# A perceiver layer on one core: four context chunks instead of six, and the first two expert slots fed in another order

## What was changed

Three things change. The context has four chunks, three of 384 columns and one of 450, so a batch has 29 units in place of 37; the raw buffer of a chunk now takes the memory of its low part, so a load waits for the last unit of the chunk before it in that buffer. VectorE's and GpSimd's splits of a chunk stand at the end of their work for a pair. In the experts, the first slot's rows are loaded one step earlier and waited for before the next w1 load, the first two w2 loads stand at the slot's start, the scatter of the slips is spread over the splits of w2, and the tables for overflowing rows are made after the first slot's splits. The second slot's rows are turned into three banks, as the first slot's were, in place of one.

```diff
-CW = 256
-CHUNKS = 6
+CW = 384
+CHUNKS = 4
 CHUNK_W = [CW] * (CHUNKS - 1) + [LC2 - CW * (CHUNKS - 1)]
-BEHIND = ["VKK", "VV", "VKK", "VV", "VKK", "VV", "VKV", "VVK"]
+BEHIND = ["VV", "V", "VV", "V", "VV", "V", "VV", "VV"]
...
-        ctx_raw = [sb(f"ctx_raw{i}", [P, DT * CHUNK_MAX]) for i in range(2)]
...
+            at, shape = -(-nc.sbuf_base // 32) * 32, [P, DT * CHUNK_W[CHUNKS - 2 + i]]
+            ctx_lo.append(mem.enter_context(nc.sbuf_tensor(f"ctx_lo{i}", shape, F32R, align_bytes=32)))
+            ctx_raw.append(nc.alloc_sbuf_tensor_at(f"ctx_raw{i}", shape, F32, offset=at))
...
             def load_ctx(b, c):
-                n = CHUNKS * b + c
-                if positive(n - 1):
-                    sp.wait_ge(ctx_lo_done, n - 1)
+                if c >= 2 or positive(b):
+                    freed, at = (b, c - 2) if c >= 2 else (b - 1, c - 2 + CHUNKS)
+                    lasts = START_LAST_OF_CHUNK if isinstance(freed, int) and freed == 0 else LAST_OF_CHUNK
+                    sp.wait_ge(kv_done, NU * freed + lasts[at] + 1)
...
         def _(pool):            # GpSimd, per pair
+                    pool.wait_ge(v_lo_done, n + 1)
+                    split_k(*later(b, par, p, 2), chunks)
                     for b_of, c in splits_at(b, p, kv):
-                        split_ctx(b_of, c, ks)
+                        split_ctx(b_of, c, n + 3)
                         chunks = chunks + 1
-                    if two_on:
-                        pool.wait_ge(v_lo_done, n + 1)
-                        split_k(*two_on, chunks)
...
         def _(dve):             # VectorE, per pair
                     rest(n, 0, kv)
-                    for b_of, c in splits_at(b, p, kv):
-                        split_ctx(b_of, c)
                     rest(n, 1, kv)
...
                         split_k(*two_on)
+                    for b_of, c in splits_at(b, p, kv):
+                        split_ctx(b_of, c)
...
+        SLIPS_BEFORE = [range(0, TT - 2), range(TT - 2, TT - 1), range(TT - 1, TT), ()]
+        def early(s):
+            return isinstance(s, int) and s <= 1
         def turned_rows(s, r):
-            return first_turned[r] if isinstance(s, int) and s == 0 else ps_r
+            return first_turned[r] if early(s) else ps_r
...
-                    if u == AHEAD and is_first(s):
+                    if u == 1 and is_first(s):
                         sp.wait_ge(dispatched, 16 * 2 * TT)
                         sp.wait_ge(tables_done, 2)
                         load_rows(0)
+                        sp.wait_ge(rows_loaded, 16)
-                    if u == IT // 2 and not last:
+                    if u == IT // 2 + (1 if is_first(s) else 0) and not last:
                         load_rows(s + 1)
...
             def slot(s, par, last, width):      # GpSimd
                 for c in range(NW2):
+                    if is_first(s):
+                        store_slips(SLIPS_BEFORE[c])
                     pool.wait_ge(w2_hi_done, NW2 * s + c + 1)
...
             def slot(s, par, last, width):      # ScalarE
                 first = is_first(s)
+                if first:
+                    e = act.value_load(slot_expert[0:1, bass.ds(0, 1)], min_val=0, max_val=E - 1)
+                    for c in range(2):
+                        load_w2(0, e, c)
...
-                    if u % WC == WC - 1 and u // WC + 1 < NW2:
+                    if u % WC == WC - 1 and u // WC + 1 < NW2 and not (first and u // WC == 0):
                         load_w2(s, e, u // WC + 1)
...
             slot_tables()                       # VectorE
-            for u in range(AHEAD):
-                split_w1(0, u)
             combine_weights()
+            split_w1(0, 0)
             for r in range(RB):
                 rest_rows(0, 0, r)
+            for u in range(1, AHEAD):
+                split_w1(0, u)
+            overflow_rows()
...
             def turn_rows(s, r):                # TensorE
-                if positive(RB * s + r) and not is_first(s):
+                if not early(s):
                     pe.wait_ge(rows_lo_done, RB * s + r)
```

More of the change, by code:

```diff
@@ L33 @@
 LC2 = LC + 1
-CW = 256
-CHUNKS = 6
+CW = 384
+CHUNKS = 4
 CHUNK_W = [CW] * (CHUNKS - 1) + [LC2 - CW * (CHUNKS - 1)]
-CHUNK_MAX = CHUNK_W[-1]
 TAIL = LC - (JT - 1) * P
@@ L115 @@
 START = [unit for c in range(CHUNKS - 1)
-         for unit in [("K", c, g) for g in range(DT)] + [("V", c, j) for j in range(2 * c, 2 * c + 2)]]
+         for unit in [("K", c, g) for g in range(DT)] + [("V", c, j) for j in range(CW // P * c, CW // P * (c + 1))]]
 LAST = CHUNKS - 1
-START += [("K", LAST, 0), ("V", LAST, JT - 3), ("K", LAST, 1), ("V", LAST, JT - 2), ("K", LAST, 2),
-          ("V", LAST, JT - 1), ("K", LAST, 3)]
+START += [unit for g in range(DT) for unit in (("K", LAST, g), ("V", LAST, JT - DT + g))]
 START_LAST_OF_CHUNK = [max(n for n, u in enumerate(START) if u[1] == c) for c in range(CHUNKS)]
@@ L204, in cross_attention @@
         wv_lo = sb("wv_lo", [P, DT, D], F32R)
-        ctx_raw = [sb(f"ctx_raw{i}", [P, DT * CHUNK_MAX]) for i in range(2)]
-        ctx_hi = [sb(f"ctx_hi{i}", [P, DT * CHUNK_MAX], F32R) for i in range(2)]
-        ctx_lo = [sb(f"ctx_lo{i}", [P, DT * CHUNK_MAX], F32R) for i in range(2)]
+        ctx_hi = [sb(f"ctx_hi{i}", [P, DT * CHUNK_W[CHUNKS - 2 + i]], F32R) for i in range(2)]
+        ctx_lo, ctx_raw = [], []
+        for i in range(2):
+            at, shape = -(-nc.sbuf_base // 32) * 32, [P, DT * CHUNK_W[CHUNKS - 2 + i]]
+            ctx_lo.append(mem.enter_context(nc.sbuf_tensor(f"ctx_lo{i}", shape, F32R, align_bytes=32)))
+            ctx_raw.append(nc.alloc_sbuf_tensor_at(f"ctx_raw{i}", shape, F32, offset=at))
         k_t, v = [sb("k_t0", [P, DT, LC2])], [sb("v0", [P, JT, D])]
-        assert nc.sbuf_base - shared.base >= shared.free_early
+        short = shared.free_early - (nc.sbuf_base - shared.base)
+        if short > 0:
+            sb("pad", [P, -(-short // 4)])
         k_t.append(sb("k_t1", [P, DT, LC2]))
@@ L351, in splits_at @@
                     found.append((b + 1, c + 2) if c + 2 < CHUNKS else (b + 2, c + 2 - CHUNKS))
-                if kv and free_at == PAIRS and p == 0 and not (isinstance(b, int) and b == 0):
+                if kv and free_at == PAIRS and p == 0:
                     found.append((b + 1, c + 2 - CHUNKS))
@@ L474, in _ @@
             load_q(0, 1)
-            load_ctx(1, 1)
             over_batches(sp, batch, last_batch)
@@ L504, in batch @@
             def batch(b, par, kv):
-                chunks = CHUNKS * (b + 1) + (2 if isinstance(b, int) and b == 0 else 1)
+                chunks = CHUNKS * (b + 1) + 1
                 for p in range(PAIRS):
                     n = PAIRS * b + p
-                    two_on = later(b, par, p, 2)
-                    ks = n + 2 if later(b, par, p, 1) else PAIRS * B
                     pool.wait_ge(v_hi_done, n + 1)
-                    pool.wait_ge(k_lo_done, ks)
+                    pool.wait_ge(k_lo_done, n + 2)
+                    pool.wait_ge(ctx_lo_done, chunks)
                     nc.gpsimd.tensor_tensor(v_parts[:, :, 1, :], v[par][:, :, 64 * p:64 * p + 64],
                                             v_parts[:, :, 0, :].bitcast(F32), ALU.subtract).then_inc(v_lo_done, 1)
+                    pool.wait_ge(v_lo_done, n + 1)
+                    split_k(*later(b, par, p, 2), chunks)
                     for b_of, c in splits_at(b, p, kv):
-                        split_ctx(b_of, c, ks)
+                        split_ctx(b_of, c, n + 3)
                         chunks = chunks + 1
-                    if two_on:
-                        pool.wait_ge(v_lo_done, n + 1)
-                        split_k(*two_on, chunks)
             def last_batch(b, par):
@@ L562, in _ @@
             pool.wait_ge(zeroed, 5)
[L563 to L567, removed]
+            for c in range(1, CHUNKS):
+                split_ctx(0, c, 0)
+            split_k(0, 0, 0, CHUNKS)
+            split_ctx(1, 0, 1)
+            split_k(0, 0, 1, CHUNKS + 1)
             over_batches(pool, batch, last_batch)
@@ L796, in _ @@
             split_ctx(0, 2)
+            dve.wait_ge(bias_loaded, 48)
             split_ctx(0, 3)
-            dve.wait_ge(bias_loaded, 48)
             for n in range(NQ):
-                if QUERY_FROM + n == START_LAST_OF_CHUNK[2] + 1:
-                    split_ctx(0, 4)
                 rest_of_query(n)
-            split_ctx(0, 5)
             dve.wait_ge(zeroed, 5)
@@ L809, in _ @@
             invert(0, 0, 0, 0)
-            split_ctx(1, 1)
             over_batches(dve, batch, last_batch)
@@ L1387, in load_rows @@
                 if positive(s):
-                    sp.wait_ge(tables_done, 5)
+                    sp.wait_ge(tables_done, 2 if isinstance(s, int) and s < E - 1 else 5)
                     sp.wait_ge(rows_turned, s * RB)
@@ L1458, in add_rows, with store_slips @@
```

(25 more changed lines are left out.)

## The program it belongs to

```python
def cross(query, context):                       # query 16x64x512, context 16x1601x512
    q, kv = query @ Wq + bq, context @ Wkv + bkv # kv holds keys and values
    attn = softmax(einsum('bhid,bhjd->bhij', q, k) * HEAD_DIM ** -0.5)
    return einsum('bhij,bhjd->bhid', attn, v).reshape(B, LQ, 512) @ Wout + bout
def experts(x):                                  # x 1024x512, w1 8x2048x512, w2 8x512x1024
    topk_w, sel = top_k(softmax(x @ router_w.T), 2)
    combine = (one_hot(sel, 8) * topk_w[..., None]).sum(axis=1)
    h = einsum('td,eid->tei', x, w1)
    y = h[..., INTER:] * silu(h[..., :INTER])
    return einsum('tei,ehi,te->th', y, w2, combine)
x = x + cross(layernorm(x), ctx_1024)
x = x + linear_attention(layernorm(x))
x = x + experts(layernorm(x))
```

## The kernel as it stood

| what | before |
|---|---|
| median of 3 runs | 2385.21 us (2383.18 to 2385.27) |
| the profiled execution's own time | 2383.86 us |
| its span | 2382.1 us |
| TensorE busy, share of the span | 2284.0 us, 96% |
| VectorE, ScalarE, GpSimd busy | 1252.4, 1083.6, 1127.8 us |
| mean granted TensorE clock | 0.982 |
| from 220 to 1600 us (batch loop): TensorE busy, clock | 1370.43 of 1380 us, 1.00 |
| from 2000 to 2050 us (experts begin): TensorE busy, clock, DMA share | 25.30 of 50 us, 0.74, 0.75 |
| from 2050 to 2080 us: TensorE busy, clock | 28.09 of 30 us, 0.87 |
| context loads, from issue to landing | 512 KB 3.8 us, 644 KB 4.9 us |

### One profiled run, no edit

The page is one execution under the profiler, slowest core; times in us unless marked ns, Lnnn a source line. Parts: engine busy times, 40 slices in busy tenths (PEclk is TensorE's granted clock), DMA queues, the critical chain, the costliest instruction groups (busy, mean ns, idle before and its releaser), DMA issues. The chain is left out here.

```text
span 2382.1 us, 41063 instructions
## 1 busy us (share of the span) xinstructions
PE 2284.0 (96%) x14457; PEld 2020.0 (85%) x14457; DVE 1252.4 (53%) x2143; ACT 1083.6 (45%) x1865; POOL 1127.8 (47%) x488
## 2 busy tenths in 40 slices
PE   8999999999999999999999999999997995899996
PEld 6798989898988989898989889898975785888885
DVE  3155455555555554555555555545567456566652
ACT  3254545444444545444545445454445322455443
POOL 1255555555555555555555555555564202434324
PEclk9999999999999999999999999999998997899998
DMA  4312121112121221112121212111130113656543
GB/s 153 109 45 54 48 50 43 51 46 64 30 72 35 65 50 53 50 43 51 47 63 30 71 36 65 49 53 50 43 113 22 36 46 129 198 180 194 182 147 82
DMA packets 146081, 175.50 MB, mean 74 GB/s; under 512 B 82112, under 2 KB 105536, under 8 KB 145856
## 3 DMA queue, kind: packets, MB, share of 16 engines
q1 hardware_dynamic: 136960, 147.11, 20.8%
q10 hardware_dynamic: 4608, 16.78, 2.3%
q0 software_dynamic: 4288, 8.67, 1.7%
HBM read 134.85 MB, written 37.65 MB: 72 GB/s over the span
## 5 line engine op out<-in xcount | busy, mean ns | idle before, releaser
L500 POOL TENSOR_TENSOR k_parts<-k_t,k_parts 64x1602 fp32r<-64x1602 f32 x128 | 426.1, 3329 | 446.7 <-DVE k_parts L592 446.6
L968 PE MATMUL ps_kv<-ctx_hi,wk_hi 128*128 128x256 f32 (+1 forms) x1536 | 461.2, 300 | 9.5 <-DVE ctx_lo L789 9.5
L968 PE MATMUL ps_kv<-ctx_hi,wk_lo 128*128 128x256 f32 (+1 forms) x1536 | 440.7, 287 | 0.0
L656 DVE TENSOR_TENSOR probs_t<-ps_pt,probs_t 128x512 fp32r<-128x512 f32 x376 | 208.0, 553 | 440.2 <-ACT probs_t L838 437.8
L968 PE MATMUL ps_kv<-ctx_lo,wk_hi 128*128 128x256 f32 (+1 forms) x1536 | 439.0, 286 | 0.0
L514 POOL TENSOR_TENSOR v_parts<-v,v_parts 128x832 fp32r<-128x832 f32 x120 | 267.3, 2227 | 321.2 <-ACT v_parts L856 320.0
L968 PE MATMUL ps_kv<-wv_hi,ctx_hi 128*128 128x512 f32 (+1 forms) x832 | 343.1, 412 | 1.9 <-DVE wv_lo L759 1.9
L968 PE MATMUL ps_kv<-wv_hi,ctx_lo 128*128 128x512 f32 (+1 forms) x832 | 327.6, 394 | 0.0
L968 PE MATMUL ps_kv<-wv_lo,ctx_hi 128*128 128x512 f32 (+1 forms) x832 | 327.4, 393 | 0.0
L826 ACT ACTIVATE k_t<-ps_kv,bk_sb 128x256 f32<-128x256 f32 (+1 forms) x384 | 186.0, 484 | 310.4 <-PE ps_kv L968 306.2
L968 PEld LDWEIGHTS ps_kv<-ctx_hi,wk_hi 128*128 128x128 f32 x1536 | 291.7, 190 | 12.4 <-issue 10.7
(11 more groups left out here) (315 smaller groups left out, 3889.5 us busy)
## 6 DMA issues: line engine op xcount, KB each, us to landing
ctx_raw<-ctx_dram SPq DMA_DIRECT2D x81, 512.0 KB, 3.8
w_raw<-w_dram SPq DMA_DIRECT2D x64, 512.0 KB, 4.1
rows_in<-zeros SPq DMA_DIRECT2D x150, 128.0 KB, 3.5
w_raw<-w_dram ACTq DMA_DIRECT2D x32, 512.0 KB, 4.1
ctx_raw<-ctx_dram SPq DMA_DIRECT2D x16, 644.0 KB, 4.9
q_blocks<-q_parts SPq DMA_DIRECT2D x256, 32.0 KB, 1.9
rows<-rows_in SPq DMA_DIRECT2D x8, 768.0 KB, 4.7
q_parts<-probs_t SPq DMA_DIRECT2D x16, 256.0 KB, 2.0
```

The lines of the kernel that those rows point to most:

```text
L500: nc.gpsimd.tensor_tensor(k_parts[64 - 64 * s:128 - 64 * s, :], k_t[par][64 * s:64 * s + 64, g, :], k_parts[64 * s:64 * s + 64, :].bitcast ...
L656: nc.vector.tensor_tensor(probs_t[0:m, j:j + k, 1, :], ps_turned[kv][g][0:m, 0:k, :], probs_t[0:m, j:j + k, 0, :].bitcast(F32), ALU.subtra ...
L968: last = nc.tensor.matmul(o, still, moving, start=(k == 0 and i == 0), stop=(k == DT - 1 and i == 2))
```

## Timing with the edit

The kernel now needs 0.70% less time.

| what | before | after |
|---|---|---|
| median | 2385.24 us (2383.18 to 2386.06) | 2366.24 us (2365.26 to 2368.67) |
| ratio, 95% interval | | 0.9930 (0.9918 to 0.9942) |
| the profiled execution's span | 2382.1 us | 2364.0 us |
| first matmul of the program | 9.5 us | 9.3 us |
| first turned probabilities (the batch loop begins) | 120.4 us | 123.0 us |

The kernel is 19 us faster. By the table 2.4 us of the span were gained before the linear attention, 1.0 us up to the first step of w1, 12.2 us in the first expert slot (47.9 us long before, 35.7 after), and 2.5 us behind it. These stages come from one trace of each kernel, and small ones carry noise: behind the first slot the eight traces of this document took 308.3 to 312.7 us, and the shortest of them has the experts as before, so the 2.5 us there are not shown to come from the change.

A forecast was written before the change was run, and what follows sets the result against it. The prediction took TensorE, busy almost without a break, to bound the batch loop, and its waits to cost time in the first expert slot. Sum: 2385 - 7 + 2 - 14 = 2366 us, 2353 to 2379 in 8 of 10 cases.

The forecast's parts named there:

- Fewer, wider key matmuls: Batch loop: same columns in 3072 key matmuls instead of 4608, about 0.006 us saved each, worth 9 us, counted as 7.
- TensorE starts 2 us later, for a larger first chunk: Program start: first chunk grows from 512 to 768 KB; with the longer splits TensorE starts about 2 us later.
- Loads that wait for the last unit of a chunk stay hidden: Batch loop: loads wait for a chunk's last unit but have two pairs, over 20 us, to land and be split.
- The experts: 14 us of 18: First expert slot: TensorE's waits of 7.2, 3.1 and 8.1 us belong together; the change takes 14 us of these 18.
- The 7.2 us for GpSimd's split of w2: TensorE's wait, placed in the first expert slot, where 16 slip scatters stand ahead of GpSimd's first split of w2.
- The rows' load about a microsecond sooner: Experts: the load of the rows goes out about a microsecond sooner.
- Spread scatters: First expert slot: with earlier w2 loads and three banks, spreading the scatters should take most of TensorE's waits.
- The weight loads may become the limit: First expert slot: weight loads already keep the DMA engines three quarters busy and may become its limit.
- The way to a slower kernel: Batch loop: only 0.7 us slack behind the values; 1 us more in each of 45 pairs gives about 2411 us.

## Afterwards

### Why the time came out as predicted, and where the steps missed

The main cause of the measured 19 us is the first expert slot: it shrank from 47.9 to 35.7 us, by 7.2 us of waits and by 5.0 us because TensorE's granted clock stayed at 1.00 where it had been 0.86 on average. Three parts of the change hold that up together. With the first two w2 loads put back alone the kernel was 6.1 us slower than the changed one; with the second slot's rows turned into one bank again, 9.2 us; with the scatters late again, by combine weights made later and all scatters in front, 7.0 us. These add up to 22 us, more than the slot's whole gain of 12.2: each alone lets TensorE run dry again, and then the clock falls too. On the kernel before, early loads and banks without the early scatters gave 7.0 us. The earlier load of the first slot's rows and the later tables for overflowing rows were not taken away alone. The second cause is the cross-attention: its part of the change alone gave 5.2 us (interval 3.3 to 7.9), where the prediction had 5, 7 gained and 2 lost.

The prediction said 2366 us and the time is 2366.24 us, but that is better than its steps were: several errors balanced, and that is luck.

- **Fewer, wider key matmuls: 7 us.** This was to come in TensorE's stream, each matmul saved being worth about 0.006 us. For the keys it did: counted from start to start without idle time, the key matmuls of the loop took 553.5 us before and 545.4 after, 8.1 us less (545.4 to 545.7 in all six kernels with four chunks, 553.5 and 555.8 in the two with six). But the prediction let all other matmuls stay as they were, and they took 7.9 us more: 4.3 us between the last score of a pair and the turn behind it, which starts 0.273 us later in place of 0.238, and 2.8 us in the value matmuls (554.1 to 556.9). Why these grew is open. So the loop's busy time stayed at 1628.3 us, and the 5.7 us by which the loop is shorter are idle time, 9.6 to 3.9 us, which the prediction did not count.
- **What that idle time was.** All of it before, and most of it after, lay where a new round of the program's loop begins, six times, once for two batches: 5.1 us of issue time, after the change 3.1, and 4.4 us of waits for VectorE's low part of the probabilities, after the change none. At these places ScalarE's first cast of turned probabilities comes late in both kernels (it stands 2.3 us before and 2.7 after in the first of them). After the change twelve key matmuls of 384 columns stand between two turns where twelve of 256 stood, 0.7 us more of other work, and VectorE's split of a context chunk, 0.7 us, no longer stands in front of the low part. No run separates the two. The issue time varies by itself: it was 9.3 us in another trace with six chunks.
- **TensorE starts 2 us later, for a larger first chunk.** The size is right and the reason is not. The first matmul starts at 8.7 to 9.4 us in the six kernels with four chunks and at 7.3 and 9.5 in the two with six, no clear difference; the loop starts at 120.9 to 123.0 us against 118.5 and 120.4. A new wait stands between, in all six and in neither of the two, which the prediction did not name: the query products stand at units 16 to 23 of now 29 units and not of 37, so the queries are stored and loaded again close to the first scores, which wait 4.4 to 4.8 us for them.
- **Loads that wait for the last unit of a chunk stay hidden.** This held: no wait for a context chunk is among TensorE's waits in the loop.
- **The experts: 14 us of 18.** The whole 19.0 us less the 5.2 of the cross-attention alone leave 13.8, so the size is right, but two terms were wrong and balanced. The 7.2 us for GpSimd's split of w2, put down to the first slot, stand in the last slot and are still 7.3 us. They were read from a list over the whole span. And the prediction had no term for the clock, 5.0 us. The waits that were really in the first slot, 9.4 us, fell by 7.2. The link that it drew, that late scatters hold GpSimd, that GpSimd holds ScalarE's queue, and that silu and the rows' low part then come late, is what the runs showed: with the scatters late again ScalarE stood 11.2 us for GpSimd's split and TensorE 8.7 us for y. One more link was missing: VectorE is held beside GpSimd's splits, for 4.8 us ahead of the longest wait before.
- **The rows' load about a microsecond sooner.** This held: from the linear attention's first values to the first step of w1 the five kernels with the new order took 126.1 to 126.5 us, the three with the old one 126.8 to 128.7.
- **Spread scatters.** With all sixteen in front again the kernel took 2365.35 us, the same within the noise. What counts is that they begin at 2011.5 and not at 2018.8 us.
- **The weight loads may become the limit.** The DMA engines' share in the slot rose from 0.70 to 0.98, at 271 GB/s, so the slot is now near that limit.
- **The way to a slower kernel, three pairs of a batch with no key or value unit behind the product of the values.** It did not happen: no wait for an exponential is among the loop's waits after.

In the first slot the first w2 load lands about 10 us after its issue on ScalarE's queue (10.6 us from 2026.2, 9.9 from 2020.3) while the w1 loads of SyncE's queue are under way; over the whole span such a load takes 4.1 us at the median before and 4.5 after. The Trainium skill, "DMA: Bandwidth & Descriptors", section "Issuing engines are not separate DMA queues", says that DMAs run on the same 16 engines and interleave whichever engine started them. The long landing agrees with that; no run here issued the load from another engine.

### What to carry to other kernels

When an engine's in-order queue holds a load or a cast that waits for something else, look up who waits behind it, and add TensorE's clock to the price: here 7.2 us of waits carried 5.0 us of a slower clock with them. Find out of every wait in a list when it happens before counting on it: the 7.2 us for GpSimd's split lay in the last slot, which the change leaves alone. Equal busy time does not mean that a saving failed: add up the distances of the starts by kind of matmul, here 8.1 us won and 7.9 lost. Parts that each remove one cause of the same stall do not add up: take each away from the finished kernel and also try them without the rest.

### What the runs showed of the hardware

A VectorE instruction with two operands in SBUF can take as long as the GpSimd instruction beside it. In the first slot after the change, start and duration in us:

```profile
2039.59 2.50 POOL L1471 TENSOR_TENSOR w_lo<-w_raw,w_hi 128x1024 fp32r<-128x1024 f32 x1 [3.35 <-ACT w_hi L1540]
2039.77 0.43 ACT L1598 ACTIVATE silu<-ps_pair 128x320 f32<-128x320 f32 x1
2039.90 2.54 DVE L1698 TENSOR_TENSOR y_lo<-y,y_hi 128x320 fp32r<-128x320 f32 x1
```

The low part of y takes 0.49 us at the median and 2.54 us here, ending 0.35 us behind GpSimd's split. The cast of a context chunk (one operand, SBUF to SBUF) in the loop is stretched likewise after the change, where it stands beside GpSimd's split of the keys: 0.95 us at the least, 3.28 at the median. Before the change it stood elsewhere, and its median, 0.683 us for a smaller chunk, was near its least, 0.681. The Trainium skill, "GPSIMD Engine Reference", section "Specifications", says that GpSimd's SBUF interfaces are shared with VectorE, with contention for instructions with two SBUF inputs or in a 2-port mode; the rows agree for the first kind, and no run here separates the modes.

The clock, in stretches of 5 us before the change (all engines; the clock is the third number from the right):

```profile
2035.00:2040.00 5.00, 1.94 (x15) 1.73 (x14) 1.34 (x3) 3.15 (x6) 3.89 (x4) 1.00 0.92 298
2040.00:2045.00 5.00, 4.61 (x21) 4.34 (x20) 5.00 (x4) 2.23 (x4) 2.38 (x1) 0.66 0.45 23
2045.00:2050.00 5.00, 0.97 (x5) 0.97 (x6) 5.00 (x5) 2.56 (x5) 2.57 (x1) 0.73 0.79 301
2050.00:2055.00 5.00, 5.00 (x23) 5.00 (x23) 0.51 (x2) 0.00 (x0) 0.00 (x0) 0.59 0.33 109
2055.00:2060.00 5.00, 3.09 (x15) 2.83 (x14) 3.49 (x4) 3.27 (x5) 1.40 (x1) 0.75 0.33 105
2060.00:2065.00 5.00, 5.00 (x33) 5.00 (x32) 2.58 (x3) 1.81 (x4) 1.07 (x1) 0.91 0.86 261
```

Two of the stretches are fully busy: from 2060 us on, at a mean of 0.91, one holds 33 matmul records, and from 2050 us on, at a mean of 0.59 and so for the most part at the lower of the two levels (1.2 GHz), the other holds 23. TensorE stood idle for 3.1 us up to 2039.3, for 4.4 up to 2049.0 and for 1.9 up to 2057.4 us, and the clock is below 1.00 in all five stretches shown from 2040 us on. As much idle time can cost nothing: in the changed kernel with all scatters in front of the first split, 4.9 us in five waits of at most 1.9 us left the slot's clock at 1.00; in the changed kernel with the first two w2 loads put back, a single wait of 4.7 us went with a slot's clock of 0.88, and the slot's matmuls were busy for 3.2 us longer.
